# A post-norm decoder layer on one core: where the probability transposes, the context transposes and the experts' weight loads stand

## The chip, the cores and the metric

The kernel runs on one core of a Trainium2 chip. The metric is the device time of one launch in microseconds. The three runs of the kernel before took 905.05, 907.23 and 911.12 us, median 907.23 us.

## The reference, cut to what matters

`x` is 32 sequences of 56 tokens with 128 features. The layer has three parts; after each part the input is added and a LayerNorm follows.

```python
x = layernorm(x + attn(x))            # delta-rule attention, 16 heads (stage A and before)
x = layernorm(x + xattn(x, ctx))      # stage B, ctx: 32 x 1500 x 128
x = layernorm(x + block(x))           # stage C (16-head attention) and the experts

def xattn(query, key, value):         # key = value = ctx; one head of 128
    scores = (query Wq + bq) (ctx Wk + bk)^T / sqrt(128)      # 56 x 1500 for a sequence
    return softmax(scores) (ctx Wv + bv)

# experts: h 1792 x 128, 8 experts, top 2 of them
hid   = relu(h W1[e] + b1[e])         # 128 -> 512
out_e = hid W2[e] + b2[e]             # 512 -> 128
moe   = sum_e out_e * ew[:, e]        # ew: softmax over the two largest gate logits
```

All eight experts are computed for all tokens, and each result is weighted with `ew`, which is zero for the experts that a token didn't choose.

## The kernel before, in words

Every engine has its own program, written out by hand in program order, and the engines meet at counting semaphores. No planner or scheduler moves anything: what stands behind a waiting instruction on an engine waits too. The names: PE is TensorE, DVE is VectorE, ACT is ScalarE, POOL is GpSimd, SP is the engine that issues every DMA of the kernel.

A tile is a pair of sequences, 112 tokens; there are 16 tiles (`NT`). **Stage B** is cross attention. `body_b(i)` is written once for each engine and is run for i = 0 to 18 without a loop instruction; in one call an engine works on several tiles: scores of tile i, probabilities and output of tile i-1, normalisation and the output projection of tile i-2, LayerNorm and the transposed state of tile i-3.

For tile i, the steps that matter here are these:

- `context` (SP, L291): two DMAs bring 1.5 MB of context into one of 5 slots `ctxr`. The next use of a slot waits for `b_pv`, the end of the outputs of the tile that used it last. `queries` (L304) brings the queries, rearranged through `qkeep`, into `qtr` (2 buffers).
- `turn(i, b)` (DVE, L930): one 32x32 stream transpose of 128 x 1536 for each of the two sequences, from `ctxr` to `cT` (2 buffers). In `body_b(i)` DVE turns tile i+1: sequence 0 at the head, sequence 1 behind the row maximum.
- `scores_b(i, k)`, k = 0 to 3 (PE, L1359): four rounds of 16 matmuls on 32-row tiles of the array, into PSUM banks 0 to 3; `beyond_b(i)` (L1372) adds the mask of the columns past the end and raises `b_sc`. Round 0 waits for `b_exp` of tile i-1, since the exponential reads the same banks.
- row maximum and bias (DVE, L1002, L1006, L1008), then the exponential with its row sum (ACT, L697, raises `b_exp`), into `px`.
- `probs_b(i, r)`, r = 0 to 2 (PE, L1380): four transposes each of `px` into bank 4 or 5; `turned_probs(i, r)` (ACT, L662) copies them to `pxT` and raises `b_pta`.
- `outputs_b(i, q)`, q = 0 to 2 (PE, L1393): eight matmuls each, in all 24, accumulated in bank 7; the last raises `b_pv`.
- normalised output `onx` (ACT, L676), its transpose (PE, L1413), copy `oxT` (ACT, L681), output projection (PE, L1416), residual and statistics (DVE, L995 to L999), reciprocal deviations (POOL, L482 to L485), LayerNorm `x2` and `h` (DVE, L1017, L1018), transpose of `h` (PE, L1422) and its copy to `xT` (ACT, L686), which stage C reads.

Stage C begins with `body_c(0)` between `body_b(16)` and `body_b(17)`, and POOL's clearing of `vpf` (L518) and the copy `hs` (L523) come first there.

**The experts** are computed in 32 turns of 448 tokens. `turn_of(n)` gives the expert and the chunk: four turns in a row for each of experts 0 to 5, then experts 6 and 7 in alternation, expert 7 first in turn 25. On PE `hidden(n)` (12 matmuls, L1445) stands before `outputs(n-1)` (4 calls, L1458). W1 is split into two parts: `upper(e)` on DVE (L1027) masks `w1r` into `w1m`, `lower(e)` on POOL (L501) subtracts, `upper_act(e)` on ACT (L715) casts; `hidden` waits for both parts (`m_wh`, `m_wl`). `w1r` and `w2r` have two buffers each. SP issues W1 and W2 of an expert together, behind a wait for the outputs of expert e-2 (`m_out`), and both DMAs count on the same semaphore `m_w`; `upper(e)` waits for both. `weigh(n)` on DVE (L1161, L1165) weights the outputs with `ewB`, which `weights_of_tokens` (SP, L340) broadcasts.

Of the kernel before, what the change touches and what calls it, by code (L numbers as in the profile page):

```python
# [14 lines left out]
NT = NB // 2  # L15
TP = 2 * NS
# [12 lines left out]
QP = 120  # L29
# [61 lines left out]
def build(nc, a, out):  # L91

    ctx = ExitStack()
    with ctx:
# [3 lines left out]
        def sem(name):  # L98
            return ctx.enter_context(nc.semaphore(name))
# [4 lines left out]
        ident = sb("ident", [128, 128])  # L104
# [139 lines left out]
        c_ht = sem("c_ht"); c_hte = sem("c_hte"); c_xm = sem("c_xm"); c_xh = sem("c_xh"); c_xl = sem("c_xl"); c_gt = sem("c_gt"); c_lg = sem("c_lg"); c_acc = sem("c_acc")  # L244

        m_link = sem("m_link"); m_e = sem("m_e"); m_ew = sem("m_ew"); m_ewt = sem("m_ewt"); m_ewe = sem("m_ewe"); m_b2 = sem("m_b2"); m_ewk = sem("m_ewk"); m_ewb = [sem(f"m_ewb{u}") for u in range(2)]
        m_b1 = sem("m_b1"); m_acc0 = sem("m_acc0"); m_w = [sem(f"m_w{u}") for u in range(2)]; m_hid = sem("m_hid"); m_relu = sem("m_relu")
# [21 lines left out]
        def _(sp):  # L269
# [59 lines left out]
            w1_v = a[F + "W1"]  # L329
            w2_v = a[F + "W2"].rearrange("e (c f) d -> e f c d", f=128)  # L330

            def expert(e, u):
                sp.dma_start(w1r[:, u, :], w1_v[e]).then_inc(m_w[u], 16)
                sp.dma_start(w2r[:, u], w2_v[e]).then_inc(m_w[u], 16)

            expert(0, 0)
            expert(1, 1)
# [7 lines left out]
            weights_of_tokens(0)  # L345
            weights_of_tokens(1)
            for e in range(2, NE):
                sp.wait_ge(m_w[e % 2], 32 * (e // 2))
                sp.wait_ge(m_wl, e - 1)
                sp.wait_ge(m_out, CH * (e - 1))  # L350
                expert(e, e % 2)
                sp.wait_ge(m_acc, (e - 1) * CH)
                weights_of_tokens(e)
            oflat = out.rearrange("b n d -> (b n) d").rearrange("(i p) d -> p i d", p=TP)
# [208 lines left out]
        def _(act):  # L563
# [105 lines left out]
            def body_b(i):  # L669
                j = i - 2  # L670
                if 0 <= j < NT:
                    act.wait_ge(b_rd, j + 1)
                    act.wait_ge(b_pv, j + 1)
                    if j >= 2:
                        act.wait_ge(b_ont, j - 1)
                    nc.scalar.activation(onx[:, j % 2, :], ps[0:QP, 7, 0:D], ACT.Identity,  # L676
                                         scale=stat(j, RDN, 1, QP)).then_inc(b_on, 1)
                    act.wait_ge(b_ont, j + 1)
                    if j >= 2:
                        act.wait_ge(b_wv, j - 1)  # L680
                    nc.scalar.copy(oxT[:, j % 2, :].rearrange("p (b n) -> p b n", b=2),  # L681
                                   ps[:, 7, 128:256].rearrange("p (b n) -> p b n", b=2)[:, :, 0:NS]).then_inc(b_one, 1)
                j = i - 3
                if 0 <= j < NT:
                    act.wait_ge(b_ht, j + 1)
                    nc.scalar.activation(xT[:, j * TP:(j + 1) * TP], ps[:, 6, 0:TP], ACT.Identity, bias=B1,  # L686
                                         scale=G1).then_inc(b_hte, 1)
                j = i - 1
                if 0 <= j < NT:
                    turned_probs(j, 0)  # L690
                if 0 <= j < NT:
                    turned_probs(j, 1)
                if i < NT:
                    act.wait_ge(b_nb, i + 1)
                    if i >= 2:
                        act.wait_ge(b_ptr, 3 * (i - 1))
                    nc.scalar.activation(px[0:QP, i % 2].rearrange("p c (g n) -> p g c n", n=JL),  # L697
                                         ps[0:QP, 0:4, 0:SW].rearrange("p g (c n) -> p g c n", n=JL), ACT.Exp, bias=stat(i, NBI, 1, QP),
                                         scale=SCALE_D, accum_out=stat(i, DEN, 1, QP)).then_inc(b_exp, 1)
                if 0 <= j < NT:  # L700
                    turned_probs(j, 2)

            def upper_act(e):

# [91 lines left out]
        def _(dve):  # L796
# [187 lines left out]
            def body_b(i):  # L984
                if i + 1 < NT:
                    turn(i + 1, 0)
                j = i - 1
                if 0 <= j < NT:
                    dve.wait_ge(b_exp, j + 1)
# [10 lines left out]
                if i < NT:  # L1000
                    dve.wait_ge(b_sc, i + 1)
                    dve.tensor_reduce(stat(i, MX, 1, QP), ps[0:QP, 0:4, 0:SW], AX.XY, ALU.max).then_inc(b_mx, 1)  # L1002
                    if i == 0:
# [3 lines left out]
                    dve.wait_ge(b_m2, i + 1)  # L1007
                    dve.tensor_scalar(stat(i, NBI, 1, QP), stat(i, M2, 1, QP), qball[:, i:i + 1], -SCALE_D,  # L1008
                                      ALU.subtract, ALU.mult).then_inc(b_nb, 1)
                if i + 1 < NT:  # L1010
                    turn(i + 1, 1)
                if 0 <= j < NT:
                    dve.wait_ge(b_rs, j + 1)
                    if j >= 4:
# [5 lines left out]
            def upper(e):  # L1020

                u = e % 2
                dve.wait_ge(m_w[u], 32 * (e // 2) + 32)
                if e >= 2:
                    dve.wait_ge(m_wh, e - 1)
                    dve.wait_ge(m_wl, e - 1)
                dve.tensor_scalar(w1m[:, u, :].bitcast(I32), w1r[:, u, :].bitcast(I32), UPPER, None,  # L1027
                                  ALU.bitwise_and).then_inc(m_wm, 1)
# [168 lines left out]
        def _(pe):  # L1197
# [206 lines left out]
                    mm.then_inc(b_pv, 1)  # L1404

            def body_b(i):
                for k in range(4):
                    if i < NT:
                        scores_b(i, k)
                    j = i - 2  # L1410
                    if k == 0 and 0 <= j < NT:
                        pe.wait_ge(b_on, j + 1)
                        pe.transpose(ps[:, 7, 128:128 + QP], onx[:, j % 2, :], ident[0:QP, 0:QP]).then_inc(b_ont, 1)  # L1413
                    if k == 2 and 0 <= j < NT:
                        pe.wait_ge(b_one, j + 1)
                        pe.matmul(ps[0:TP, 7, 256:384], oxT[:, j % 2, :], xwvT[:, :], start=True, stop=True).then_inc(b_wv, 1)  # L1416
                    j = i - 3
                    if k == 1 and 0 <= j < NT:
                        pe.wait_ge(b_h, j + 1)
                        if j >= 1:  # L1420
                            pe.wait_ge(b_hte, j)
                        pe.transpose(ps[:, 6, 0:TP], stage[0:TP, j % 4, 2, :], ident[0:TP, 0:TP]).then_inc(b_ht, 1)  # L1422
                if i < NT:
                    beyond_b(i)
                j = i - 1
                if 0 <= j < NT:
                    probs_b(j, 0)
                if 0 <= j < NT:
                    probs_b(j, 1)
                    outputs_b(j, 0)  # L1430
                    probs_b(j, 2)
                    outputs_b(j, 1)
                    outputs_b(j, 2)


            def hidden(n):
# [11 lines left out]

            def outputs(n):
                e, c = turn_of(n)  # L1450
                pe.wait_ge(m_w[e % 2], 32 * (e // 2) + 32)
                pe.wait_ge(m_relu, FC * (n + 1))
                if n == 2:
                    pe.wait_ge(m_ewe, CH)
                elif n >= 3:
                    pe.wait_ge(m_wt, n - 2 if n < 5 else n - 1)
                for f in range(FC):
                    mm = pe.matmul(ps[:, out_bank(n), 0:CW], w2r[:, e % 2, f, :], hid[:, n % 2, f, :], start=(f == 0), stop=(f == FC - 1))  # L1458
                mm.then_inc(m_out, 1)
# [186 lines left out]
```

## Time and profile before

| | us |
|---|---|
| median of three runs | 907.23 |
| the profiled execution, its own time | 910.17 |
| its span in the trace | 908.2 |
| stage B, first round of scores to first projection of stage C | 406.7 to 573.2 |
| experts, start of the first to start of the last output matmul (L1458) | 712.4 to 898.0 |

| engine | busy us | share of the span |
|---|---|---|
| PE | 779.3 | 86% |
| DVE | 572.8 | 63% |
| POOL | 340.8 | 38% |
| ACT | 266.2 | 29% |

1.97 us of the execution lie outside the span (910.17 against 908.2). The shares are averages over stages of different kinds. Stage B is regular: from tile 3 on every tile looks like the one before, 9.86 us apart. So is the experts' stage, with 5.43 us for a turn. A page of the profile gives for each group of instructions what its engine waited for; the timeline gives single instructions with their start, which is what the argument about a regular stage needs.

### The profile page before, as it was taken

To read this page: it belongs to the slowest core of one execution; us is meant where nothing else is said; L and a number is where in the kernel's file an instruction comes from. 1 tells how busy PE (TensorE), PEld (TensorE's weight loads), DVE (VectorE), ACT (ScalarE), POOL (GpSimd) and SP (SyncE) were. 2 spreads that over 40 slices of the span, in tenths; PEclk is the share of its full clock that TensorE was granted. 3 is DMA by queue.
4 is the path that set the end of the run, shared out by engine and by line. 5 is a ranking of instruction groups with operands and counts; after the bars stand their busy time and mean duration, and the time that the engine had idled before them with its cause. 6 is when DMAs were issued, how large, how long until landed. Compare 5 with 4: busy or idle time off the path is not lost. (4 is left out here: it accounts for less than half of the span.)

```text
span 908.2 us, 16015 instructions
## 1 busy us (share of the span) xinstructions
PE 779.3 (86%) x6308; PEld 529.1 (58%) x6308; DVE 572.8 (63%) x992; ACT 266.2 (29%) x488; POOL 340.8 (38%) x432
## 2 busy tenths in 40 slices
PE   6979889898998968987989988577677899999796
PEld 3669777655444347964555555355555656776573
DVE  5445988999998965655776774388884322322234
ACT  2900000000000014532443444134444344444241
POOL 7213656666675743830211211434544000000014
PEclk9866999999999998977999999679975899999898
DMA  3000000000000038042878851000000032122101
GB/s 75 1 1 1 1 1 1 0 1 1 0 0 1 0 90 190 23 111 56 193 166 188 192 114 36 1 1 2 2 0 1 1 110 101 64 65 64 64 10 31
DMA packets 27781, 44.48 MB, mean 49 GB/s; under 512 B 12491, under 2 KB 21373, under 8 KB 27715
## 3 DMA queue, kind: packets, MB, share of 16 engines
q1 hardware_dynamic: 27715, 43.56, 19.2%
q8 instruction: 46, 0.75, 0.4%
q14 instruction: 20, 0.16, 0.1%
HBM read 41.66 MB, written 1.89 MB: 48 GB/s over the span
## 5 line engine op out<-in xcount | busy, mean ns | idle before, releaser
L436 POOL TENSOR_TENSOR early<-R 128x128 f32<-128x128 f32 (+6 forms) x112 | 168.8, 1507 | 121.4 <-DVE R L912 116.6
L1269 PE MATMUL ps<-early,head_win 128*128 128x64 f32 (+6 forms) x448 | 136.1, 432 | 13.9 <-DVE R L865 12.9
L1259 PE MATMUL ps<-R,blockones 128*128 128x8 f32 (+54 forms) x440 | 123.7, 408 | 18.1 <-DVE R L841 12.6
L1259 PEld LDWEIGHTS ps<-R,blockones 128*128 128x128 f32 x440 | 78.6, 215 | 59.7 <-DVE R L841 38.7
L1269 PEld LDWEIGHTS ps<-early,head_win 128*128 128x128 f32 x448 | 80.6, 214 | 50.6 <-POOL early L436 18.1
L1458 PE MATMUL ps<-hid,w2r 128*128 128x448 f32 x256 | 102.4, 543 | 1.6 <-DVE qx L1170 0.9
L724 ACT ACTIVATE hid<-ps,b1e 128x448 f32<-128x448 f32 x128 | 76.5, 635 | 85.8 <-PE ps L1445 85.8
L912 DVE TENSOR_TENSOR R<-R 128x16 f32<-128x16 f32 (+54 forms) x110 | 86.8, 790 | 4.0 <-DVE R L906 0.3
L906 DVE TENSOR_TENSOR R<-ps,R 128x16 f32<-128x16 f32 (+54 forms) x110 | 67.7, 615 | 24.1 <-PE ps L1259 23.9
L1458 PEld LDWEIGHTS ps<-hid,w2r 128*128 128x128 f32 x256 | 48.4, 191 | 40.7 <-issue 39.1
L841 DVE TENSOR_TENSOR R<-R 128x16 f32<-128x16 f32 (+54 forms) x110 | 68.7, 625 | 3.8
L615 ACT ACTIVATE R<-R 128x256 f32<-128x256 f32 (+5 forms) x6 | 5.7, 951 | 212.7 <-DVE R L865 212.7
L1369 PE MATMUL ps<-R,qtr 32*56 32x384 f32 x1024 | 60.6, 545 | 4.6 <-DVE R L936 4.2
L1445 PE MATMUL ps<-xh,w1h 128*128 128x448 f32 x128 | 58.9, 460 | 5.4 <-POOL w1l L501 5.4
L1161 DVE TENSOR_TENSOR R<-ps,R 128x448 f32<-128x448 f32 x32 | 19.9, 623 | 68.5 <-PE ps L1458 60.7
L1400 PE MATMUL ps<-R 125*56 125x128 f32 x768 | 52.0, 278 | 12.8 <-ACT R L666 12.8
L501 POOL TENSOR_TENSOR w1l<-w1r,R 128x512 fp32r<-128x512 f32 x8 | 10.2, 1274 | 138.0 <-DVE R L1027 138.0
L936 DVE STREAM_TRANSPOSE R<-R 128x1536 f32<-128x1536 f32 x32 | 56.4, 1767 | 0.1
L1400 PEld LDWEIGHTS ps<-R 125*56 125x56 f32 x768 | 40.3, 129 | 22.6 <-ACT R L666 20.1
L1445 PE MATMUL ps<-xh,w1l 128*128 128x448 f32 x128 | 49.3, 385 | 0.0
L1445 PE MATMUL ps<-xl,w1h 128*128 128x448 f32 x128 | 49.0, 383 | 0.0
L537 POOL TENSOR_TENSOR R<-R,small 120x896 f32<-120x896 f32 x16 | 27.1, 1694 | 52.7 <-DVE small L1094 52.7
(249 smaller groups left out, 1236.0 us busy)
## 6 DMA issues: line engine op xcount, KB each, us to landing
R<-in_ctx SPq DMA_DIRECT2D x16, 1344.0 KB
R<-ewk SPq DMA_DIRECT2D x8, 896.0 KB, 4.4
qtr<-qkeep SPq DMA_DIRECT2D x64, 56.0 KB, 3.9
R<-in_ctx SPq DMA_DIRECT2D x16, 156.0 KB
w1r<-in_L_ffn_W SPq DMA_DIRECT2D x8, 256.0 KB, 2.7
w2r<-in_L_ffn_W SPq DMA_DIRECT2D x8, 256.0 KB, 3.2
res<-in_x SPq DMA_DIRECT2D x1, 896.0 KB, 6.5
qkeep<-qx SPq DMA_DIRECT2D x8, 112.0 KB, 2.2
```

The lines of the kernel that those rows point to most:

```text
L436: nc.gpsimd.tensor_tensor(o, K[:, bs, 0:W], Q[:, bs, t:t + 1].broadcast_to([128, HB, W]), ALU.mult).then_inc(s_Tq, 1)
L724: nc.scalar.activation(hid[:, n % 2, f, :], ps[:, 1 + f, 0:CW], ACT.Relu, bias=b1e[:, e % 2, f:f + 1]).then_inc(m_relu, 1)
L841: dve.tensor_tensor(Tw[:, half, 0:HB * t].rearrange("p (b j) -> p b j", j=t), K[:, bs, 0:t], Wv[:, bs, t:t + 1].broadcast_to([128, HB, t]) ...
L906: dve.tensor_tensor(x.rearrange("p (c b j) -> p c b j", c=2, j=t), ps[:, 2 * half:2 * half + 2, 0:GB * t].rearrange("p c (b j) -> p c b j" ...
L912: dve.tensor_tensor(K[:, bs, 0:t], K[:, bs, 0:t], x.rearrange("p (b j) -> p b j", j=t), ALU.subtract).then_inc(s_K, 1)
L936: dve.transpose(cT[:, i % 2, b].rearrange("p c k n -> p (c k n)"), ctxr[:, i % SLOTS, b, :]).then_inc(b_tr, 1)
L1259: mm = pe.matmul(ps[:, 2 * half + c, 0:GB * t], blockones[:, :], Tw[:, half, c * GB * t:(c + 1) * GB * t], start=True, stop=True)
L1269: mm = pe.matmul(ps[:, 4 + 2 * half + c, 0:GB * W], head_win[:, (7 - t % T8) * H:(15 - t % T8) * H], Tq[:, half, t % 2, c * GB * W:(c + 1) ...
L1369: pe.matmul(ps[64 * b:64 * b + NS, g, 0:SW], qtr[rs, w, k, b * NS:(b + 1) * NS], cT[rs, w, b, :, k, :], start=(k == 0), stop=(k == 3 and g ...
L1400: mm = pe.matmul(ps[64 * b:64 * b + NS, 7, 0:D], pxT[0:CR, j % 2, c * QP + 64 * b:c * QP + 64 * b + NS], ctxr[0:CR, j % SLOTS, b, c * D:(c ...
L1445: mm = pe.matmul(ps[:, 1 + f, 0:CW], w[:, e % 2, f * 128:(f + 1) * 128], x[:, c * CW:(c + 1) * CW], start=(part == 0), stop=(part == 2))
L1458: mm = pe.matmul(ps[:, out_bank(n), 0:CW], w2r[:, e % 2, f, :], hid[:, n % 2, f, :], start=(f == 0), stop=(f == FC - 1))
```

## The change: what it does

Four things are moved. None adds or removes arithmetic.

1. On PE `probs_b(i-1, 0)` moves from behind the scores of tile i to between score rounds 0 and 1, and `probs_b(i-1, 1)` to between rounds 1 and 2. `outputs_b(i-1, 0)` follows the scores directly, `probs_b(i-1, 2)` comes behind it.
2. On ACT the copy of the first group comes before the `xT` copy, and the copy of the third group before the exponential instead of behind it.
3. On DVE both context transposes stand at the head of `body_b`.
4. SP loads W1 of expert e as soon as `w1r` is free (`m_wl`), and W2 behind the wait for `m_out`. They count on two semaphores, `m_w` and `m_wo`; `upper(e)` waits for W1 alone, `outputs` for W2.

```diff
-            def expert(e, u):
-                sp.dma_start(w1r[:, u, :], w1_v[e]).then_inc(m_w[u], 16)
-                sp.dma_start(w2r[:, u], w2_v[e]).then_inc(m_w[u], 16)
...
+            def first_matrix(e):
+                sp.dma_start(w1r[:, e % 2, :], w1_v[e]).then_inc(m_w[e % 2], 16)
+
+            def second_matrix(e):
+                sp.dma_start(w2r[:, e % 2], w2_v[e]).then_inc(m_wo[e % 2], 16)
+
...
             for e in range(2, NE):
-                sp.wait_ge(m_w[e % 2], 32 * (e // 2))
                 sp.wait_ge(m_wl, e - 1)
+                first_matrix(e)
                 sp.wait_ge(m_out, CH * (e - 1))
-                expert(e, e % 2)
+                second_matrix(e)
                 sp.wait_ge(m_acc, (e - 1) * CH)
                 weights_of_tokens(e)
...
+                j = i - 1
+                if 0 <= j < NT:
+                    turned_probs(j, 0)
                 j = i - 3
                 if 0 <= j < NT:
                     act.wait_ge(b_ht, j + 1)
...
                 if 0 <= j < NT:
-                    turned_probs(j, 0)
-                if 0 <= j < NT:
                     turned_probs(j, 1)
+                    turned_probs(j, 2)
                 if i < NT:
                     act.wait_ge(b_nb, i + 1)
...
-                if 0 <= j < NT:
-                    turned_probs(j, 2)
...
             def body_b(i):
                 if i + 1 < NT:
                     turn(i + 1, 0)
+                    turn(i + 1, 1)
...
-                if i + 1 < NT:
-                    turn(i + 1, 1)
...
-                dve.wait_ge(m_w[u], 32 * (e // 2) + 32)
+                dve.wait_ge(m_w[u], 16 * (e // 2) + 16)
...
+                live_i, p, q, r = i < NT, i - 1, i - 2, i - 3
+                if live_i:
+                    scores_b(i, 0)
+                if 0 <= q < NT:
+                    pe.wait_ge(b_on, q + 1)
+                    pe.transpose(ps[:, 7, 128:128 + QP], onx[:, q % 2, :], ident[0:QP, 0:QP]).then_inc(b_ont, 1)
+                if 0 <= p < NT:
+                    probs_b(p, 0)
+                if live_i:
+                    scores_b(i, 1)
+                if 0 <= r < NT:
...
+                    pe.transpose(ps[:, 6, 0:TP], stage[0:TP, r % 4, 2, :], ident[0:TP, 0:TP]).then_inc(b_ht, 1)
+                if 0 <= p < NT:
+                    probs_b(p, 1)
+                if live_i:
+                    scores_b(i, 2)
+                if 0 <= q < NT:
+                    pe.wait_ge(b_one, q + 1)
+                    pe.matmul(ps[0:TP, 7, 256:384], oxT[:, q % 2, :], xwvT[:, :], start=True, stop=True).then_inc(b_wv, 1)
+                if live_i:
+                    scores_b(i, 3)
                     beyond_b(i)
-                j = i - 1
-                if 0 <= j < NT:
-                    probs_b(j, 0)
-                if 0 <= j < NT:
-                    probs_b(j, 1)
-                    outputs_b(j, 0)
-                    probs_b(j, 2)
-                    outputs_b(j, 1)
-                    outputs_b(j, 2)
+                if 0 <= p < NT:
+                    outputs_b(p, 0)
+                    probs_b(p, 2)
+                    outputs_b(p, 1)
+                    outputs_b(p, 2)
...
-                pe.wait_ge(m_w[e % 2], 32 * (e // 2) + 32)
+                pe.wait_ge(m_wo[e % 2], 16 * (e // 2) + 16)
```

**PE, one tile in the middle of stage B** (`qtr` marks a round of scores, `onx` and `stage` the two single transposes, `xwvT` the projection, `edge` the mask, `ident,R` the probability transposes). Before:

```order
L1369 MATMUL ps<-R,qtr 56x384 [waits b_exp,b_qte0,b_tr]
L1369 MATMUL ps<-R,qtr 56x384 x7
L1413 MATMUL ps<-ident,onx 128x120 [waits b_on]
L1369 MATMUL ps<-R,qtr 56x384 x8
L1422 MATMUL ps<-ident,stage 128x112 [waits b_hte,b_h]
L1369 MATMUL ps<-R,qtr 56x384 x8
L1416 MATMUL ps<-xwvT,oxT 112x128 [waits b_one]
L1369 MATMUL ps<-R,qtr 56x384 x8
L1375 MATMUL ps<-edge 56x12x3 x2
L1389 MATMUL ps<-ident,R 128x120 [waits b_pta,b_exp]
L1389 MATMUL ps<-ident,R 128x120 x3
L1389 MATMUL ps<-ident,R 128x120 [waits b_pta]
```

And after the change:

```order
L1371 MATMUL ps<-R,qtr 56x384 [waits b_exp,b_qte0,b_tr]
L1371 MATMUL ps<-R,qtr 56x384 x7
L1414 MATMUL ps<-ident,onx 128x120 [waits b_on]
L1391 MATMUL ps<-ident,R 128x120 [waits b_pta,b_exp]
L1391 MATMUL ps<-ident,R 128x120 x3
L1371 MATMUL ps<-R,qtr 56x384 x8
L1423 MATMUL ps<-ident,stage 128x112 [waits b_hte,b_h]
L1391 MATMUL ps<-ident,R 128x120 [waits b_pta]
L1391 MATMUL ps<-ident,R 128x120 x3
L1371 MATMUL ps<-R,qtr 56x384 x8
L1430 MATMUL ps<-xwvT,oxT 112x128 [waits b_one]
L1371 MATMUL ps<-R,qtr 56x384 x8
```

Each moved group of four stands directly behind a single transpose that was there already. The mask and the first outputs follow the last round.

**ACT, the same stretch** (`onx`, `oxT`, `xT` as above, `COPY R<-ps 125x480` is a copy of a transposed group, the long `ACTIVATE` the exponential). Before:

```order
L676 ACTIVATE onx<-ps,small 120x128 [waits b_ont,b_pv,b_rd]
L681 COPY oxT<-ps 128x112 [waits b_wv,b_ont]
L686 ACTIVATE xT<-ps,cols 128x112 [waits b_ht]
L666 COPY R<-ps 125x480 [waits b_pv,b_ptr]
L666 COPY R<-ps 125x480 [waits b_ptr]
L697 ACTIVATE R,small<-ps,small 120x4x12x32 [waits b_ptr,b_nb]
L666 COPY R<-ps 125x480 [waits b_ptr]
```

And after the change:

```order
L679 ACTIVATE onx<-ps,small 120x128 [waits b_ont,b_pv,b_rd]
L684 COPY oxT<-ps 128x112 [waits b_wv,b_ont]
L669 COPY R<-ps 125x480 [waits b_pv,b_ptr]
L692 ACTIVATE xT<-ps,cols 128x112 [waits b_ht]
L669 COPY R<-ps 125x480 [waits b_ptr] x2
L702 ACTIVATE R,small<-ps,small 120x4x12x32 [waits b_ptr,b_nb]
```

The third copy has changed places with the exponential; the next instruction behind the exponential is now `onx` of the next tile.

**SP, the first loads of experts 2 and 3.** Before:

```order
L343 DMA ewk<-qx 8x1792 [waits m_ewe]
L340 DMA R<-ewk 128x1792 [waits m_ewk]
L340 DMA R<-ewk 128x1792
L333 DMA w1r<-in_L_ffn_W 128x512 [waits m_out,m_wl,m_w0]
L334 DMA w2r<-in_L_ffn_W 128x4x128
L340 DMA R<-ewk 128x1792 [waits m_acc]
L333 DMA w1r<-in_L_ffn_W 128x512 [waits m_out,m_wl,m_w1]
```

And after the change:

```order
L346 DMA ewk<-qx 8x1792 [waits m_ewe]
L343 DMA R<-ewk 128x1792 [waits m_ewk]
L343 DMA R<-ewk 128x1792
L333 DMA w1r<-in_L_ffn_W 128x512 [waits m_wl]
L336 DMA w2r<-in_L_ffn_W 128x4x128 [waits m_out]
L343 DMA R<-ewk 128x1792 [waits m_acc]
L333 DMA w1r<-in_L_ffn_W 128x512 [waits m_wl]
```

The order of the DMAs is the same; the wait for `m_out` has moved from W1 to W2.

## Rows read from the trace of the kernel before

**Rows 1.** Windows: start:end, us, busy of PE, PEld, DVE, ACT, POOL, PEclk, DMA share, GB/s.
```profile
406.00:420.00 14.00, 9.38 (x124) 4.28 (x130) 7.49 (x8) 1.63 (x2) 0.00 (x0) 0.62 0.09 19
440.00:460.00 20.00, 18.31 (x274) 11.03 (x276) 13.71 (x22) 8.34 (x16) 3.63 (x10) 1.00 0.81 185
850.00:860.00 10.00, 6.69 (x17) 5.21 (x18) 3.47 (x5) 5.27 (x9) 1.27 (x1) 0.66 0.35 121
```

**Rows 2.** Timeline, one tile of stage B: start, duration, what; in brackets the idle time before.
```profile
446.70 0.90 PE L1369 MATMUL ps<-R,qtr 32*56 32x384 f32 x16
...
447.52 0.14 PEld L1413 LDWEIGHTS ps<-ident,onx 120*128 120x128 f32 x1 [0.60 <-ACT onx L676]
...
447.78 0.89 PE L1369 MATMUL ps<-R,qtr 32*56 32x384 f32 x16
...
450.19 0.29 DVE L995 TENSOR_TENSOR stage<-ps,res 112x128 f32<-112x128 f32 x1 [2.77 <-PE ps L1416]
...
450.81 0.25 PE L1375 MATMUL ps<-edge 1*56 1x36 f32 x4
...
450.99 0.82 PEld L1389 LDWEIGHTS ps<-ident,R 120*128 120x128 f32 x8
...
451.66 1.02 ACT L666 COPY R<-ps 125x480 f32<-125x480 f32 x2 [2.25 <-PE ps L1389]
452.27 0.84 PEld L1400 LDWEIGHTS ps<-R 125*56 125x56 f32 x16 [0.46 <-ACT R L666]
...
453.40 1.54 ACT L697 ACTIVATE R<-ps,small 120x1536 f32<-120x1536 f32 x1 [0.73 <-DVE small L1008]
...
454.84 0.19 ACT L697 ACTIVATION_READ_ACCUMULATOR R<-ps,small 120x1 f32 x1
454.94 0.55 ACT L666 COPY R<-ps 125x480 f32<-125x480 f32 x1
...
455.54 0.84 PEld L1400 LDWEIGHTS ps<-R 125*56 125x56 f32 x16 [0.85 <-ACT R L666]
...
456.56 0.90 PE L1369 MATMUL ps<-R,qtr 32*56 32x384 f32 x16
```

**Rows 3.** Timeline, the second tile's scores and the end of stage B.
```profile
416.36 5.42 PE L1369 MATMUL ps<-R,qtr 32*56 32x384 f32 x64 [4.22 <-DVE R L936]
...
563.26 0.19 ACT L697 ACTIVATION_READ_ACCUMULATOR R<-ps,small 120x1 f32 x1
...
565.14 0.37 ACT L676 ACTIVATE onx<-ps,small 120x128 f32<-120x128 f32 x1 [1.24 <-issue]
565.56 0.32 PE L1413 MATMUL ps<-ident,onx 120*128 120x120 f32 x1 [0.52 <-ACT onx L676]
...
566.23 0.47 PE L1416 MATMUL ps<-xwvT,oxT 128*112 128x128 f32 x2 [0.24 <-ACT oxT L681]
...
573.16 0.45 PE L1501 MATMUL ps<-R,wqkv 128*128 128x112 f32 x2 [1.86 <-POOL R L523]
```

**Rows 4.** Chain that ended last, from turn 24 to turn 27 of the experts.
```profile
842.47 2.43 PE ps L1445 x12
...
848.36 3.10 DMA w2r<-in_L_ffn_W
...
851.98 1.28 POOL w1l L501
853.31 4.85 PE ps L1445 x12
...
861.64 2.42 PE ps L1445 x12
...
867.07 2.43 PE ps L1445 x12
```

**Rows 5.** Timeline of DVE and SP around expert 7.
```profile
831.99 0.33 SPq L340 DMA_DIRECT2D R<-ewk  x1
...
851.48 0.43 DVE L1027 TENSOR_SCALAR R<-w1r 128x512 int32<-128x512 int32 x1 [13.12 <-DMA w2r<-in_L_ffn_W]
```

More of the change, by code:

```diff
@@ L246, in build @@
         m_link = sem("m_link"); m_e = sem("m_e"); m_ew = sem("m_ew"); m_ewt = sem("m_ewt"); m_ewe = sem("m_ewe"); m_b2 = sem("m_b2"); m_ewk = sem("m_ewk"); m_ewb = [sem(f"m_ewb{u}") for u in range(2)]
-        m_b1 = sem("m_b1"); m_acc0 = sem("m_acc0"); m_w = [sem(f"m_w{u}") for u in range(2)]; m_hid = sem("m_hid"); m_relu = sem("m_relu")
+        m_b1 = sem("m_b1"); m_acc0 = sem("m_acc0"); m_w = [sem(f"m_w{u}") for u in range(2)]; m_wo = [sem(f"m_wo{u}") for u in range(2)]; m_hid = sem("m_hid"); m_relu = sem("m_relu")
         m_out = sem("m_out"); m_acc = sem("m_acc"); m_wm = sem("m_wm"); m_wh = sem("m_wh"); m_wl = sem("m_wl");m_wt = sem("m_wt"); f_tr = sem("f_tr"); f_add = sem("f_add")
@@ L330, in _ @@
             w2_v = a[F + "W2"].rearrange("e (c f) d -> e f c d", f=128)
-            def expert(e, u):
-                sp.dma_start(w1r[:, u, :], w1_v[e]).then_inc(m_w[u], 16)
-                sp.dma_start(w2r[:, u], w2_v[e]).then_inc(m_w[u], 16)
-            expert(0, 0)
-            expert(1, 1)
+            def first_matrix(e):
+                sp.dma_start(w1r[:, e % 2, :], w1_v[e]).then_inc(m_w[e % 2], 16)
+            def second_matrix(e):
+                sp.dma_start(w2r[:, e % 2], w2_v[e]).then_inc(m_wo[e % 2], 16)
+            for e in range(2):
+                first_matrix(e)
+                second_matrix(e)
             def weights_of_tokens(e):
@@ L347, in _ @@
             for e in range(2, NE):
-                sp.wait_ge(m_w[e % 2], 32 * (e // 2))
                 sp.wait_ge(m_wl, e - 1)
+                first_matrix(e)
                 sp.wait_ge(m_out, CH * (e - 1))
-                expert(e, e % 2)
+                second_matrix(e)
                 sp.wait_ge(m_acc, (e - 1) * CH)
@@ L1406, in body_b @@
             def body_b(i):
[L1407 to L1422, printed above, removed]
@@ L1423, in body_b @@
-                if i < NT:
-                    beyond_b(i)
-                j = i - 1
-                if 0 <= j < NT:
-                    probs_b(j, 0)
-                if 0 <= j < NT:
-                    probs_b(j, 1)
-                    outputs_b(j, 0)
-                    probs_b(j, 2)
-                    outputs_b(j, 1)
-                    outputs_b(j, 2)
+                live_i, p, q, r = i < NT, i - 1, i - 2, i - 3
[4 more added lines that the diff above has]
+                    pe.transpose(ps[:, 7, 128:128 + QP], onx[:, q % 2, :], ident[0:QP, 0:QP]).then_inc(b_ont, 1)
@@ new lines, in body_b @@
+                if 0 <= p < NT:
[3 more added lines that the diff above has]
+                if 0 <= r < NT:
+                    pe.wait_ge(b_h, r + 1)
+                    if r >= 1:
+                        pe.wait_ge(b_hte, r)
+                    pe.transpose(ps[:, 6, 0:TP], stage[0:TP, r % 4, 2, :], ident[0:TP, 0:TP]).then_inc(b_ht, 1)
[3 more added lines that the diff above has]
+                    scores_b(i, 2)
```

## The prediction

> **What bounds the kernel now.** I read the windows first, then the timeline of one tile of stage B, then the chain of waits through the experts.
>
> In stage B PE is the busy engine (18.31 of 20 us) at a granted clock of 1.00, that is 2.4 GHz, with the DMA engines at 0.81 [rows 1]. The timeline shows that it isn't simply full. A tile repeats every 9.86 us (456.56 less 446.70), and in it the weight loads stand still for 0.46 us before the first outputs and for 0.85 us before the last, both times for a copy on ACT [rows 2]. PE's own work is therefore 9.86 - 0.46 - 0.85 = 8.55 us. What sets the pace is a loop over three engines, cut here at three points [rows 2]:
>
> - first round of scores to the mask matmul: 450.81 - 446.70 = 4.11 us;
> - mask to the end of the exponential (row maximum, bias, exponential, the read of its sum, ending at 455.03): 4.22 us;
> - end of the exponential to the next scores: 456.56 - 455.03 = 1.53 us. Only here stand the third copy, from 454.94, and the last outputs, from 455.54.
>
> In the experts PE is full except once. Turns follow each other every 5.43 us (867.07 less 861.64), but from turn 24 to turn 26 it takes 861.64 - 842.47 = 19.17 us [rows 4]. The chain goes there through the DMA of W2, DVE's mask and POOL's subtraction. DVE has stood for 13.12 us behind a semaphore that counts both matrices [rows 5].
>
> **The change, stage B.** Round 0 of tile i still needs the end of exponential i-1, which reads the same banks. What the change takes out of the third piece is the copy and the last outputs: the copy now comes before the exponential, and the outputs run while it does. What is left there is the handover from ACT to PE; a copy that ends at 455.49 releases PE at 455.54, so 0.05 us. What it puts into the first piece is two groups of four transposes. Eight of them in a row occupy the weight loads for 0.82 us [rows 2], so I take 0.41 us a group. The order shows that each stands behind a single transpose at which PE leaves the tiled rounds anyway, so no further change of mode is paid. New period: 4.11 + 0.82 + 4.22 + 0.05 = **9.20 us**, 0.66 us less than 9.86, and above PE's own 8.55.
>
> Both ends of the group's price: four transposes can't take less than the 0.41 us of a full stream. The single transpose occupies PE for 0.26 us before the next round starts (447.78 less 447.52), 0.16 more than its share of a stream, so a group that pays for a change of mode of its own takes 0.57 us. With 0.57 the period is 9.52 us. I take 0.41, because of where the groups stand, and keep 0.57 for the range. The Trainium skill, "TensorEngine Tiling (Array Packing)", section Key Properties, says that a change of tiling mode drains the engine, which would speak against breaking up the rounds; by it every group would pay, as in the 9.52 us. The 0.16 us of the single transpose agrees that such a cost exists.
>
> Does another engine take the pace at 9.20?
>
> - ACT: the third group now follows the first outputs. Counted from the mask it starts after 0.18 + 1.02 us (the step to 450.99, and one outputs call, 455.54 to 456.56), its copy 0.67 us later (450.99 to 451.66) and ends 0.55 us after that: 2.42 us. The exponential starts 2.59 us after the mask [rows 2]. It fits, with 0.17 us to spare: the thinnest margin here, late by as much as the outputs are late. The copy before `xT` costs nothing, since ACT waits 2.25 us before the first copies now; the outputs that need the first two copies come later than before.
> - DVE: the second turn moves from behind the maximum to the head, LayerNorm of tile i-2 comes earlier by its length. DVE does the same work and waits 2.77 us in a tile before L995 [rows 2], so 2.1 us remain. If that cover went, the maximum would be late and with it the exponential.
> - SP's queue: queries and contexts are issued in the same order and wait for the same events. The DMA share rises with the pace to 0.81 x 9.86 / 9.20 = 0.87. Context i+1 is issued two tiles before its turn.
>
> Count. Bodies 2 to 14 give 13 x 0.66 = 8.6 us, less 0.2 in body 2, which has no `stage` transpose, so that the second group pays 0.16 itself: 8.4 us. Bodies 0 and 1 I put at zero. Scores of tile 1 wait 4.22 us for a turn [rows 3], and the turn is earlier now, but exponential 0 ends just before 416.36 and holds them in its place; tile 1 has no single transposes, and runs at half clock (0.62 over the window [rows 1], four rounds in 5.42 us [rows 3]). At the end, `onx` follows exponential 15 at once, 0.37 + 0.05 us instead of 2.11 (563.45 to 565.56), which gains 1.7 us, less the 0.82 in the rounds of tile 15; the projection then stands behind both groups, 1.1 us behind the transpose instead of 0.67. Net 0.5 us. Stage C begins (573.16 [rows 3]) behind POOL, which hangs on this projection. **Stage B: 8.9 us.**
>
> **The change, experts.** The stall costs 19.17 - 2 x 5.43 = **8.3 us**: 5.4 us of standing, and the rest because PE runs turn 25 at half clock afterwards (0.66 in the window [rows 1], 4.85 us for 12 matmuls instead of 2.43 [rows 4]). In the changed kernel SP sends W1 of expert 7 right behind the broadcast at 831.99 [rows 5]; with 3.10 us to land [rows 4] it is there by 836. DVE masks it in turn 23; POOL can subtract once hidden 23 is through (842.47 - 5.43 + 2.43 = 839.5), and is done by 840.8, 7.1 us before hidden 25 is due at 847.9. W2 still waits for the outputs of turn 23, lands at 851.5, and is needed by outputs 25 at 847.9 + 5.43 + 2.43 = 855.8. So nothing is late next. For experts 2 to 6 DVE's waits vanish as well, but PE never stood for them: zero. W1 of expert 2 now follows the first broadcasts directly and shares the DMA engines with them; they gate `weigh(0)`, which PE needs only three turns later, at outputs 3: zero.
>
> **Sum.** 8.9 + 8.3 = 17.2 us. The profiled execution takes 910.17 us, so 893.0; against the median of 907.23, which lies 2.9 us below it, **890.0 us**.
>
> **Rivals.**
>
> 1. The broken rounds cost as much as the loop saves. That is the case at 0.74 us a group (1.48 / 2). For it: the rounds' matmuls overlap across row groups, and a break may cost more behind a long group than behind one transpose; a single transpose lasts 0.32 us, four without overlap 1.28. Against it: eight in a row took 0.82 [rows 2]. Stage B then gives nothing: 907.2 - 8.3 = 899.
> 2. The change doesn't do what it says for expert 7. SP is strictly in order: W1 of expert 7 stands behind the broadcast of expert 6, which waits for `weigh(19)`. If that chain moved by over 7 us, the stall would stay, 907.2 - 8.9 = 898. Against it: the broadcast's row.
> 3. Slower: PE's clock falls in stage B. The two pauses of a tile become one of about 0.65 us before round 0 (9.20 less 8.55), recurring in every tile. A round at half clock takes 5.42 / 4 = 1.36 us against 0.82 between starts (447.52 less 446.70), so four cost 2.1 us a tile more, outputs not counted: period 11.3, 15 tiles x 1.5 = 22 us lost, 8.3 gained: 921. It decides against the change from 17.2 / 2.1, about 8 tiles, on. Against it: the clock is 1.00 today with more standing in a tile [rows 1]; where it fell, PE had stood 4.22 us [rows 3] or over 5. The Trainium skill, "TensorE: Matmul & The Clock Gate", section A second HAM failure mode: psum-queue depth-cycling, describes a kernel whose clock goes back and forth through short pauses in each iteration; the 1.00 of this trace doesn't bear that out here.
>
> **How the numbers follow.** Forecast 0.74, rival 1 0.12, rival 2 0.07, rival 3 0.07. With groups at 0.57 us the forecast becomes 890 + 15 x 0.32 = 895. The three runs spread by 6 us, and stage C, whose half-clock stretches may fall otherwise, adds to that, so the forecast's own range is 885 to 896. The first two rivals take it to 899. About 1% of the time, 9 us, is what can be told from no change; faster than 898.2 us is all of the forecast but 0.02, and half of each of rivals 1 and 2: 0.82; the other halves and the rest make 0.12; slower 0.06, rival 3 nearly whole.
>
> **What would show it.** In the changed profile: rounds 0 of neighbouring tiles 9.20 us apart; the mask 4.93 us behind round 0; PE's one wait of a tile before round 0, for the exponential's row sum, and none before outputs; the third copy ending just before the exponential; no wait of DVE's mask L1029 for a DMA; hidden 25 starting 5.43 us after hidden 24 with the clock at 1.00. The prediction is wrong if the mask comes over 5.6 us behind round 0, if the exponential starts later than 2.6 us after the mask, or if the clock in stage B falls below 1.00.

## The result and the profile after

The changed kernel takes 895.13 us (median; 892.79 to 898.19) beside 908.6 us for the kernel before on the same chip. The ratio is 0.9846, 95% interval 0.9812 to 0.988: about 1.5% faster and clear of 1, by 13.5 us where 17.2 were forecast. Its profiled execution takes 898.19 us (span 896.3 us), 12.0 us less than the 910.17 us of the profiled execution before. By place (us; stage B from its first scores to the first projection of stage C, stage C from there to turn 2 of the experts):

| | before | after | gain | forecast |
|---|---|---|---|---|
| up to stage B | 406.74 | 407.33 | -0.6 | 0 |
| stage B | 166.42 | 160.92 | 5.5 | 8.9 |
| stage C | 142.47 | 143.68 | -1.2 | 0 |
| turns 24 to 27 | 24.60 | 16.30 | 8.3 | 8.3 |

Nothing was changed in stage C. Over the traces of this study, all but the tenth experiment's, it takes between 139.1 and 144.3 us, in no relation to the edits. Profiled executions can thus differ by 5 us there alone, and stage B is compared below by its own span.

The windows of the changed kernel, to be read against [rows 1] (us, busy of PE, PEld, DVE, ACT, POOL, PEclk, DMA share, GB/s):

```profile
440.00:460.00 20.00, 18.70 (x294) 11.59 (x286) 14.41 (x25) 8.45 (x16) 3.63 (x10) 1.00 0.79 201
520.00:540.00 20.00, 17.45 (x264) 10.56 (x260) 13.37 (x22) 8.33 (x17) 3.36 (x10) 1.00 0.41 101
850.00:860.00 10.00, 10.00 (x38) 6.89 (x37) 2.21 (x4) 4.76 (x8) 0.00 (x0) 1.00 0.01 4
```

PE is full around turn 26, where it had 6.69 of 10 us at a clock of 0.66. In stage B it does more in 20 us than before, but in the second window less than in the first. One tile, from the timeline, beside [rows 2]:

```profile
445.62 0.90 PE L1371 MATMUL ps<-R,qtr 32*56 32x384 f32 x16 [0.65 <-ACT R L702]
...
446.45 0.32 PE L1414 MATMUL ps<-ident,onx 120*128 120x120 f32 x1
...
446.60 0.57 PE L1391 MATMUL ps<-ident,R 120*128 120x120 f32 x4
...
447.11 0.90 PE L1371 MATMUL ps<-R,qtr 32*56 32x384 f32 x16
...
450.55 0.25 PE L1377 MATMUL ps<-edge 1*56 1x36 f32 x4
...
452.31 1.96 PE L1402 MATMUL ps<-R 125*56 125x128 f32 x32
452.41 0.56 ACT L669 COPY R<-ps 125x480 f32<-125x480 f32 x1 [3.16 <-PE ps L1391]
...
453.14 1.54 ACT L702 ACTIVATE R<-ps,small 120x1536 f32<-120x1536 f32 x1 [0.17 <-DVE small L1012]
...
454.58 0.19 ACT L702 ACTIVATION_READ_ACCUMULATOR R<-ps,small 120x1 f32 x1
```

The next tile's round 0 starts at 454.92. Round 0 to mask is 450.55 - 445.62 = 4.93 us, mask to the end of the row sum 454.77 - 450.55 = 4.22, the handover 454.92 - 454.77 = 0.15: a period of 9.30 us. PE waits once, before round 0. The third copy ends at 452.97, 0.17 us before the exponential.

But not every tile takes 9.30. The distances from mask to mask, the last 13 of the 15, were all 9.85 to 9.87 us before. Now they are, in us, 9.30 9.31 9.30 9.30 9.39 9.31 10.04 9.48 9.48 10.29 10.05 9.31 9.30: on top of 9.30 each, 2.9 us. PE's timeline shows where:

```profile
492.22 1.63 PE L1371 MATMUL ps<-R,qtr 32*56 32x384 f32 x16 [0.65 <-ACT R L702]
...
502.26 1.08 PE L1371 MATMUL ps<-R,qtr 32*56 32x384 f32 x16 [0.65 <-ACT R L702]
...
511.92 0.90 PE L1371 MATMUL ps<-R,qtr 32*56 32x384 f32 x16 [0.83 <-ACT R L702]
...
518.61 1.74 PE L1402 MATMUL ps<-R 125*56 125x128 f32 x27
521.75 0.54 PE L1402 MATMUL ps<-R 125*56 125x128 f32 x5 [1.40 <-issue]
...
528.90 1.41 PE L1402 MATMUL ps<-R 125*56 125x128 f32 x21
531.46 0.87 PE L1402 MATMUL ps<-R 125*56 125x128 f32 x11 [1.15 <-issue]
```

PE stops in the middle of the outputs, for 1.40 and 1.15 us, with no semaphore in sight ("issue"), and rounds that take 0.90 us take 1.63 and 1.08. The chain through the experts, beside [rows 4]:

```profile
838.81 2.43 PE ps L1450 x12
841.24 3.01 PE ps L1463 x8
844.24 2.43 PE ps L1450 x12
846.67 3.01 PE ps L1463 x8
849.68 2.43 PE ps L1450 x12
852.10 3.01 PE ps L1463 x8
855.11 2.43 PE ps L1450 x12
```

Turns follow each other every 5.43 us. On DVE the mask of expert 7 no longer waits for a transfer:

```profile
834.62 0.42 DVE L1029 TENSOR_SCALAR R<-w1r 128x512 int32<-128x512 int32 x1
```

### The profile page after: what moved, and what is told of

It is laid out like the page before. It is cut to its first block, busy times and chain, and to the rows that moved or that the text cites. A ratio compares the mean times of both kernels' runs of the same rounds, so it can differ in the third digit from the quotient of the medians.

```text
span 896.3 us, 16009 instructions
## 1 busy us (share of the span) xinstructions
PE 773.6 (86%) x6308; PEld 529.0 (59%) x6308; DVE 571.0 (64%) x992; ACT 266.8 (30%) x488; POOL 340.5 (38%) x432
## 4 chain that ended last, share of the span: by engine, by line
PE 50%; DVE 16%; POOL 14%; issue 12%; ACT 6%; SPq 1%; DMA 0%; DVEq 0%; POOLq 0%; ACTq 0%
POOL early L439 11%; PE ps L1463 11%; PE ps L1450 9%; PE ps L1371 6%; PE ps L1271 3%; PE ps L1332 3%; DVE small L1006 3%; PE ps L1261 3%; DVE R L915 2%; ACT R L702 2%; PE ps L1391 2%; PE ps L1307 2%; DVE R L909 2%; POOL R L540 1%; DVE small L1074 1%
## 5 line engine op out<-in xcount | busy, mean ns | idle before, releaser
L1402 PE MATMUL ps<-R 125*56 125x128 f32 x768 | 49.4, 276 | 3.0 <-issue 2.6
L485 POOL TENSOR_TENSOR small<-small,eps_ln 112x1 f32<-112x1 f32 x16 | 3.0, 191 | 120.5 <-DVE small L1003 120.5
```

Of the source, the lines that this page charges most:

```text
L1402: mm = pe.matmul(ps[64 * b:64 * b + NS, 7, 0:D], pxT[0:CR, j % 2, c * QP + 64 * b:c * QP + 64 * b + NS], ctxr[0:CR, j % SLOTS, b, c * D:(c ...
```

## The experiments

Each was run beside the kernel before on its chip; "period" is the distance between masks where it is steady, "pauses" what the last 13 distances have above it, both from the profiled execution.

| experiment | median us | ratio to before, 95% | period | pauses | stage B |
|---|---|---|---|---|---|
| changed kernel | 895.13 | 0.9846 [0.9812, 0.988] | 9.30 | 2.9 | 160.9 |
| 1 cross attention only | 903.84 | 0.9969 [0.9937, 1.0001] | 9.30 | 3.9 | 162.7 |
| 2 experts only | 897.97 | 0.9906 [0.9875, 0.9937] | 9.86 | 0 | 166.4 |
| 3 small contexts | 894.67 | 0.9877 [0.9843, 0.9911] | 9.30 | 0 | 158.9 |
| 4 groups inside rounds | 920.38 (one run) | | 11.15 | 0 | 185.6 |
| 5 one group | 891.69 | 0.98 [0.9772, 0.9827] | 8.89 | 4.4 | 156.2 |
| 6 turn behind maximum | 897.67 | 0.9866 [0.9836, 0.9896] | 9.30 | 1.8 | 160.0 |
| 7 late copy | 926.55 (one run) | | 10.68 | 4.8 (clock) | 186.8 |
| 8 fine contexts | 894.33 | 0.9843 [0.9811, 0.9875] | 9.30 | 0 | 158.1 |
| 9 one group, fine contexts | 886.22 | 0.9751 [0.9711, 0.979] | 8.90 | 1.2 | 153.6 |
| 10 row pieces | 1435.82 | 1.5797 [1.5734, 1.5861] | 42 | | |
| 11 changed kernel again | 897.51 | 0.9868 [0.9836, 0.99] | 9.30 | 2.4 | 160.2 |
| 12 fine contexts again | 891.16 | 0.981 [0.9772, 0.9847] | 9.30 | 0 | 159.3 |

**1 and 2: each half alone.** In the first the experts' loads are as before; the second is the kernel before with this and no more:

```
-            expert(0, 0)
-            expert(1, 1)
+            for e in range(2):
+                first_matrix(e)
+                second_matrix(e)
...
-                sp.wait_ge(m_w[e % 2], 32 * (e // 2))
...
+                first_matrix(e)
...
-                expert(e, e % 2)
+                second_matrix(e)
```

> The changed kernel with the experts' loads as before: both matrices behind the outputs, one semaphore. Theory: the parts are independent, so the stall before turn 25 comes back whole (8.3 us) and stage B keeps what it gained in the changed kernel's trace, 4.9 us between the starts of stage C (573.16 against 568.25), 5.5 us counted from the first scores. Against the kernel before: 4 to 6 us faster. Rival: the gain of stage B is eaten by the stages behind it, within 1 us of the kernel before.

> The kernel before with the two semaphores and the early load of W1 alone. Theory: the 19.17 us from turn 24 to turn 26 become 10.9 us, nothing else moves: 8.3 us faster than before, 899 to 900 us. Rival: the early W1 loads share the DMA engines with the broadcasts of ewB and make a weighing late, then less than 7 us faster, with PE waiting for DVE somewhere in turns 2 to 23.

The experts' half gives 8.8 us (906.74 to 897.97), turns 24 to 27 take 16.30 us. The first half gives 2.9 us, its interval touching 1, where 4 to 6 were expected. Its trace shows 3.7 us gained in stage B: PE's pauses are in it too, 3.9 us.

**3: what makes PE pause.**

```
+                w = slice(0, NCC * D if i < SLOTS else D)
-                sp.dma_start(ctxr[0:CE, u], ctx_v[i][0:CE]).then_inc(b_ctx[u], 16)
+                sp.dma_start(ctxr[0:CE, u][:, :, w], ctx_v[i][0:CE][:, :, w]).then_inc(b_ctx[u], 16)
```

> The changed kernel, but from tile 5 on each context DMA brings 1 of the 12 columns of 128, so stage B computes on old contexts; the number of DMAs and the waits stay. In the changed kernel five tiles take 9.39 to 10.29 us instead of 9.30, by pauses of PE for which the trace shows no semaphore, the clearest 1.40 us amid the outputs. Theory A, PE's instructions arrive late because their own DMA queues behind the contexts: the pauses go, tiles 3 to 15 are 9.30 us apart, stage B is 2.9 us shorter. Theory B, PE's instruction supply is short by itself now that the tile is denser: the pauses stay, the time is that of the changed kernel within 0.5 us. Theory C, a late context or query transfer holds an engine: the pauses go too, but then the changed kernel's trace would show DVE or PE released by a DMA, which it doesn't.

Every distance from the third on is 9.30 or 9.31 us, and stage B is 2.0 us shorter than in the changed kernel (2.9 were expected). PE's program is the same, so the pauses come with the contexts' traffic.

**4: the groups in the middle of rounds 1 and 2.** What does breaking a round cost?

```
+                if live_i:
+                    scores_b(i, 1, range(2))
...
-                    scores_b(i, 1)
+                    scores_b(i, 1, range(2, 4))
```

> The changed kernel with the first and second group of transposes moved from beside the single transposes into the middle of score rounds 1 and 2, eight matmuls on each side. Theory: each group now pays for its own change of tiling mode, 0.16 us by the single transpose of the kernel before, so round 0 to mask grows from 4.93 to 5.25 us and the period from 9.30 to 9.62. Rival: changes of mode are free and the 0.16 belongs to the single transpose's drain, then 4.93 stays. Other rival: halving a round costs as much as a pause in its overlap, 0.4 us or more each, period 10.1 or more.

From the timeline of PE:

```profile
462.28 0.90 PE L1371 MATMUL ps<-R,qtr 32*56 32x384 f32 x16 [0.65 <-ACT R L702]
...
463.36 0.87 PE L1371 MATMUL ps<-R,qtr 32*56 32x384 f32 x8
464.16 0.63 PE L1391 MATMUL ps<-ident,R 120*128 120x120 f32 x4
464.72 0.87 PE L1371 MATMUL ps<-R,qtr 32*56 32x384 f32 x8
465.52 0.32 PE L1425 MATMUL ps<-ident,stage 112*128 112x112 f32 x1
```

The group takes 0.56 us (464.16 to 464.72), the price with a change of mode of its own that the prediction took from the single transpose, 0.57. Half a round takes 0.80 us (463.36 to 464.16), as long as the whole one from 462.28 to 463.11, 0.83: with two of the four row groups at work, nothing is saved. Two rounds so broken cost 2 x (1.60 - 0.83) = 1.54 us, the two groups 2 x 0.15 = 0.30 more than at 0.41; with the 9.30 that makes 11.14, and the period is 11.15 us. The 9.62 expected left out the rounds; the second rival, that a halved round costs 0.4 us or more, is what happened.

**5: the second group behind the mask.** Only the first group stays in the rounds.

```
-                if 0 <= p < NT:
-                    probs_b(p, 1)
...
-                    outputs_b(p, 0)
+                    probs_b(p, 1)
                     probs_b(p, 2)
+                    outputs_b(p, 0)
```

> The changed kernel with the second group of transposes taken out of the rounds again: behind the mask stand the second and third group, then the outputs. Theory: the loop is round 0 to mask (4.93 - 0.41 = 4.52 us), mask to row sum 4.22, handover 0.15: 8.89 us instead of 9.30, and PE's own work, about 8.6, still fits. Over 13 tiles 5.3 us less in stage B. Against that stand the DMA pauses: the DMA engines would be at 0.81 x 9.86 / 8.89 = 0.90, so I expect 1 to 3 us more of pauses than the changed kernel's 2.9. Net 2 to 5 us faster than the changed kernel. Rival: PE becomes the bound and the copies come late, because two groups and three outputs must fit between mask and row sum; then the period stays at 9.2 or more, no gain.

```profile
447.89 0.90 PE L1371 MATMUL ps<-R,qtr 32*56 32x384 f32 x16 [0.39 <-ACT R L702]
...
452.41 0.25 PE L1377 MATMUL ps<-edge 1*56 1x36 f32 x4
452.59 1.04 PE L1391 MATMUL ps<-ident,R 120*128 120x120 f32 x8
...
453.56 2.83 PE L1402 MATMUL ps<-R 125*56 125x128 f32 x48
```

The mask comes 4.52 us behind round 0, the period is 8.89: a group moved out of the loop gives back 0.41 us. It costs nothing behind the mask, where PE used to wait 0.65 us for the exponential and now waits 0.39.

**6: the second context turn back behind the maximum** (DVE).

```
-                    turn(i + 1, 1)
...
+                if i + 1 < NT:
+                    turn(i + 1, 1)
```

> The changed kernel with the second context transpose back behind the row maximum. It would end about 2.6 + 1.8 = 4.3 us after the mask, and the next round 0 starts 4.37 us after it. Theory: the move of the turn is worth next to nothing, period 9.30 to 9.40, the kernel within 1.5 us of the changed one. Rival: the turn is late for round 0 because the profile's margins of 0.1 us are not margins, PE then waits for DVE in each tile, period over 9.5, more than 3 us slower.

The period stays 9.30, and stage B is 0.9 us shorter with 1.1 us less in pauses. That the two turns now stand together at the head is worth nothing.

**7: the third copy back behind the exponential** (ACT).

```
-                    turned_probs(j, 2)
...
+                if 0 <= j < NT:
+                    turned_probs(j, 2)
```

> The changed kernel with the third copy back behind the exponential on ACT, as in the kernel before. Theory: the copy and the last outputs are back in the loop; the copy ends 4.13 + 0.56 = 4.69 us after the mask, the outputs take 1.02, so the period is 4.93 + 4.69 + 0.05 + 1.02 = 10.7 us, 1.4 more than 9.30, and the kernel slower than the one before, 914 to 918 us. So the transposes in the rounds are a cost, and ACT's order is what pays. Rival: the transposes in the rounds pay by themselves and the copy's place matters little: period under 9.9.

```profile
440.82 1.54 ACT L701 ACTIVATE R<-ps,small 120x1536 f32<-120x1536 f32 x1 [3.89 <-DVE small L1013]
...
442.35 0.55 ACT L669 COPY R<-ps 125x480 f32<-125x480 f32 x1
...
442.95 1.09 PE L1403 MATMUL ps<-R 125*56 125x128 f32 x16 [1.88 <-ACT R L669]
443.97 0.89 PE L1372 MATMUL ps<-R,qtr 32*56 32x384 f32 x16
...
486.69 1.51 PE L1372 MATMUL ps<-R,qtr 32*56 32x384 f32 x16
```

The period is 9.86 + 0.82 = 10.68 us, worse than before: the groups' price is paid and the third piece of the loop is not shortened. The kernel is slower still, 926.55 us where 914 to 918 were expected, by something that the period does not show. PE now stands 1.88 us in every tile; four of the 15 distances are 12.2 us, and there a round takes 1.51 us. The clock granted in one of them, from the windows:

```profile
486.50:490.50 4.00, 4.00 (x43) 1.44 (x39) 0.91 (x2) 1.18 (x3) 0.00 (x0) 0.57 0.67 177
```

That is the mechanism of the third rival: short waits that recur in each tile, and then a clock near its lower level, 1.2 GHz. It came with 1.88 us of standing in a tile; with the changed kernel's 0.65 it does not occur, its clock is 1.00 from 421.4 us to the end of stage B.

**8, 11, 12: the contexts in pieces of 2 KB.** The same bytes, each row of 6 KB in three transfers:

```
+                for k in range(3):
+                    w = slice(4 * D * k, 4 * D * (k + 1))
+                    sp.dma_start(ctxr[0:CE, u][:, :, w], ctx_v[i][0:CE][:, :, w]).then_inc(b_ctx[u], 16)
```

> The changed kernel with each context DMA cut into three by columns, so that a row's piece is 2 KB instead of 6 KB; bytes, slots and waits stay, there are six DMAs for a tile instead of two. If PE's instructions wait behind single large pieces of context in the DMA engines, smaller pieces let them through: the pauses shrink from 2.9 us over stage B to under 1. If it is the load of the engines as such, the pauses stay within 1 us of that, and smaller pieces may add a little transfer time. Either way SP spends about 1.5 us more for a tile on issuing.

> The changed kernel once more, beside e12_fine_again on the same chip. If PE's pauses come by chance of when a packet meets the instructions' own transfers, their places differ from the first trace (there at the 9th to 13th distance between masks, 2.9 us in all), and stage B takes 159 to 162 us. Time 893 to 897.

> e8_fine_contexts once more, for the direct comparison with the changed kernel. If the pauses are in every execution, it is 2 to 3 us faster than e11_changed_again (ratio to the kernel before smaller by 0.002 to 0.003); if they are only in the profiled one, the two medians agree within 1 us.

The pauses are gone in both traces with pieces. The window to put beside the changed kernel's 17.45 us:

```profile
520.00:540.00 20.00, 18.69 (x286) 11.46 (x285) 14.84 (x24) 9.27 (x18) 3.63 (x10) 1.00 0.47 125
```

The eighth experiment's median did not show it by itself (894.33 beside 895.13 on another chip). On one chip the medians are 897.51 and 891.16, in the direction forecast but 6.4 us apart where 2 to 3 were expected, and stage B differs by 0.9 us between the two traces; the two ratios' intervals overlap, so the size is not settled.

The changed kernel's second trace stops PE at the same places, behind 27 and, a tile later, behind 21 of the 32 outputs:

```profile
521.32 1.74 PE L1402 MATMUL ps<-R 125*56 125x128 f32 x27
524.46 0.54 PE L1402 MATMUL ps<-R 125*56 125x128 f32 x5 [1.40 <-issue]
...
531.61 1.41 PE L1402 MATMUL ps<-R 125*56 125x128 f32 x21
533.90 0.87 PE L1402 MATMUL ps<-R 125*56 125x128 f32 x11 [0.88 <-issue]
```

So the place is not chance, as the expectation allowed, but belongs to PE's program. A tile has 132 recorded matmuls and as many weight loads. From one stop to the next it is six of each less, 252 records, and the trace holds 4 semaphore instructions of PE between them, which the pages don't count: 256 instructions, in each of the five traces that stop at these two places. The shorter pauses fit the same spacing, the long rounds at 492.22 and 502.26 with them. The changed kernel's page lists the transfers of instructions:

```profile
q8 instruction: 46, 0.75, 0.4%
```

46 packets of 16 KB each. PE's 13,017 instructions in the trace are 51 blocks of 256, the last not full. The Trainium skill, "Runtime: NRT & Kernel Launch", section Instruction fetch mechanics, says that an engine's instructions are refilled in 16 KiB blocks of 256 through a DMA queue of the sequencer's own, at a cost that is mostly hidden. The block agrees with the 256 instructions and the 16 KB packets; that it is hidden holds for the kernel before and not for this one.

The trace also shows the arrival. The DMA view of the changed kernel, from 519.0 to 519.5 us and from 528.5 to 529.0:

```profile
q8 instruction: 1, 0.02, 15.7%
...
q8 instruction: 1, 0.02, 16.9%
```

A share of 15.7% of 16 engines over 0.5 us is one packet of 1.26 us. By the trace's own times it runs from 519.02 to 520.28, and PE goes on at 521.75, 1.47 us after its end; the next runs from 528.62 to 529.98, and PE goes on at 531.46, 1.48 us after.

Call lead the time from the end of such a packet to the moment when PE begins its next block of 256. In the changed kernel the lead shrinks from 4.9 us (for the packet that ends at 443.49) to 4.1, 3.3, 1.6 and 2.4, and then it is 1.5 or 1.6 at five blocks in a row, until the contexts are in. That is why the tiles before have no pauses under the same traffic. In the five traces with 6 KB packets and pauses (the changed kernel twice, experiments 1, 5 and 6) 28 distances between masks are too long, and each holds one beginning of a block with a lead of 1.3 to 1.6 us; where the lead is longer, none is. From 440 to 550 us the lead is never under 3.5 us in the kernel before, where a tile takes 9.86 us, never under 4.4 with small contexts, and never under 2.2 with pieces of 2 KB at a period of 9.30.

So PE stops because its next block of instructions is late, and the contexts' traffic in 6 KB packets makes it late. Where on its way the block loses the time is open: its packet takes 1.2 to 1.8 us in the changed kernel's steady tiles beside 0.9 us when the contexts are in, a difference smaller than the lead that is lost, and what holds up the start of the packet stands in no trace.

**9: one group and fine contexts.**

> The order of e5_one_group with the contexts' transfers of e8_fine_contexts (each context row of 6 KB in three pieces of 2 KB). Theory A, that PE's pauses come with the 6 KB packets of the contexts: all distances between masks from the third tile on are 8.89 to 8.91 us, stage B takes 158.1 - 14 x 0.41 = 152.4 us against 156.2 in e5_one_group, and the time is 885 to 889. Rival, that the pauses belong to the profiled execution alone and the timed ones don't have them: the trace shows 8.89 all along as well, but the median stays at that of e5_one_group, 890 to 892.

886.22 us, the fastest of all: 23.1 us below the kernel before and 11.3 below the changed kernel on the same chip. The expectation failed in one point: 1.2 us of pauses are left, the largest again at the block that ends 43 of 48 outputs into a tile, 1.4 us after the end of an instruction packet. Three pauses of 0.1 us in the tiles before it come at leads near 3 us and are not explained:

```profile
512.47 2.61 PE L1404 MATMUL ps<-R 125*56 125x128 f32 x43
515.99 0.54 PE L1404 MATMUL ps<-R 125*56 125x128 f32 x5 [0.91 <-issue]
```

Stage B is 6.6 us shorter than in the changed kernel's second trace; the rest of the 11.3 stands outside the edit's reach (stage C took 139.5 us in this trace, near the lowest of all) and isn't claimed for it. The twelfth experiment, which differs by the one group alone, is 4.9 us slower on the same chip (891.16).

**10: pieces by partitions.**

```
+                c1, c2 = CE // 3, 2 * CE // 3
+                for lo, hi in ((0, c1), (c1, c2), (c2, CE)):
+                    sp.dma_start(ctxr[lo:hi, u], ctx_v[i][lo:hi]).then_inc(b_ctx[u], 16)
```

> The changed kernel with each context's large transfer (112 partitions) cut into three of 37 or 38 partitions, so that SP issues four transfers a tile in place of two, while the packets stay as long as they were (6 KB). If it is the packets' length that makes PE pause, the pauses stay: the mean distance between masks over the last 13 is 9.45 to 9.6 us, and the time is that of the changed kernel, 893 to 897. If it is that one large transfer puts all its packets into the queues at once, and more transfers with SP's issue time between them (0.4 us each) are enough, the pauses go as in e8_fine_contexts: 9.30 or 9.31 throughout, stage B 158 us.

Neither: 1435.82 us. All five engines stand in this window; its row, and the data queue in the DMA view of it:

```profile
440.00:480.00 40.00, 0.00 (x0) 0.00 (x0) 0.00 (x0) 0.00 (x0) 0.00 (x0) 0.50 0.08 33
...
q1 hardware_dynamic: 237, 1.34, 8.4%
```

A share of 0.084 of 16 engines is 1.3 engines, for 33 GB/s, some 25 GB/s an engine, where the changed kernel moves 201 GB/s at a share of 0.79. So the transfers of 37, 37 and 38 partitions run on one or two engines at a time. The Trainium skill, "DMA: Bandwidth & Descriptors", section Why a DMA increments its semaphore by 16 and not by 1, gives the rule: the largest number up to 16 that divides the outer dimension, so 112 partitions use 16 engines, 37 one and 38 two. The 1.3 engines agree. The question of the experiment, length of the packets or their number at once, stays open.

## Why the prediction held, point by point

The forecast was 890 us, its own range 885 to 896; the median is 895.13. The prediction also named 895 us, for groups that cost 0.57 us each. That the median falls there is chance: the groups cost 0.41, and the 5 us came from terms that the prediction had smaller or not at all.

- **Experts: right in size and cause.** 8.3 us forecast, 24.60 - 16.30 = 8.3 measured, and 8.8 with that half alone. The mask of expert 7 runs in turn 23, as worked out, and the second rival is out.
- **Groups at 0.41 us: right.** The mask is 4.93 us behind round 0, the fifth experiment gives 0.41 back for one group, and the fourth shows the 0.56 that one with a change of mode would have cost. The first rival is out.
- **Mask to row sum: right,** 4.22 us again; the thin margin of 0.17 us before the exponential is there to the hundredth. The seventh experiment shows what it guards: with that copy late the same kernel is slower than before.
- **Handover: mis-sized.** "A copy that ends at 455.49 releases PE at 455.54, so 0.05 us": it is 0.15 from the row sum to round 0. The row used was of another instruction pair. Why this one takes longer was not tested. Thirteen tiles, 1.3 us.
- **DMA and SP: the step that failed.** The prediction raised the DMA share to 0.87 and asked only whether the contexts would be in time. They are. What is late is something the prediction had no line for: PE's own instructions, 2.9 us in the profiled execution. Each stop ends 1.3 to 1.6 us after a packet of instructions, and experiments 3, 8 and 12 take the stops away without touching PE's program.
- **Stage B's beginning and end: 0.3 us forecast, 1.2 measured.** No run was made for this term. So 8.9 becomes 13 x 0.56 = 7.3, less 2.9, plus 1.2: 5.6, where the table has 5.5.
- **Second turn at DVE's head: costed at nothing,** and worth nothing (experiment 6).
- **Third rival:** excluded for this kernel by a clock of 1.00, but its mechanism is real (experiment 7), and 1.88 us of standing in a tile brought it in where 0.65 did not.

## What to carry to other kernels

In a loop that goes through several engines, cut the period at the hand-overs and ask of each operation which piece it stands in; the gain of a move is what leaves the longest chain less what enters it, and each operation should go where its engine waits anyway: here the second group belonged behind the mask. When PE stops with "issue" and no semaphore, count the instructions between two stops, look for a packet of the instruction queue just before each, and try the large transfers that run beside it in smaller pieces along the free dimension. Keep the partition count of a transfer a multiple of 16.

## What was not expected of the hardware

- PE stops for up to 1.4 us at fixed places 256 instructions apart while the contexts' 6 KB packets load the DMA engines, and not, or by 1.2 us in all at a period of 8.90, with pieces of 2 KB.
- With packets of 6 KB, each of these stops ends 1.3 to 1.6 us after a 16 KB packet of instructions has ended.
- Half a round on two of four 32-row groups takes 0.80 us, a whole one 0.83.
- The changed kernel's DMA share did not rise to the 0.87 forecast: 0.79, at 201 GB/s in place of 185.
- A transfer of 37 or 38 partitions ran at some 25 GB/s an engine on 1.3 engines, and the kernel took 1.58 times as long.
